# A ViT layer with experts: values projected by 128-token tiles and regrouped by SBUF transfers, query and key weights cast on ScalarE

## The edit

The values are projected over the five token tiles, in ten halves, where there were twelve. The results go to a new tile `v_rows`, which lies where the patches were, and ten transfers from SBUF to SBUF bring its rows to their places in `v_sb`; the first value product waits for all of them. The first expert is loaded after them. The eight casts of Wq and Wk go from VectorE to ScalarE, and the order of the pieces becomes: first the first half of both matrices, then the second. The query and key units begin with the first four rests in place; the last early one waits for all eight.

```diff
+        v_rows = sb("v_rows", [128, NT, 1024], f32, r_patch)
-        bv_sb = sb("bv_sb", [W3, 1024], f32)
+        bv_sb = sb("bv_sb", [128, 1024], f32)
-        W_PIECES = [(i, c, half) for i in (2, 0, 1) for c in range(DC) for half in range(2)]
+        W_PIECES = [(2, c, half) for c in range(DC) for half in range(2)]
+        W_PIECES += [(i, c, half) for half in range(2) for i in range(2) for c in range(DC)]
+        V_MOVES = [(t, a, max(s, ts), min(s + n, ts + tn)) for t, (ts, tn) in enumerate(TILES)
+                   for a, (s, n) in enumerate(AT) if max(s, ts) < min(s + n, ts + tn)]
...
# SyncE
-            sp.wait_ge(patch_mm, NT)
+            for t, a, first_row, end_row in V_MOVES:
+                sp.wait_ge(v_ready, 2 * (t + 1))
+                sp.dma_start(v_sb[first_row - AT[a][0]:end_row - AT[a][0], a, :],
+                             v_rows[first_row - TILES[t][0]:end_row - TILES[t][0], t, :]).then_inc(v_grouped, 16)
+            sp.wait_ge(v_grouped, 16 * len(V_MOVES))
             load_expert(0)
...
# GpSimd, per piece
-                pool.wait_ge(w_hi_ready, k + 1)
+                if i == 2:
+                    pool.wait_ge(w_hi_ready, k + 1)
+                else:
+                    pool.wait_ge(wqk_hi_ready, k - V_PIECES + 1)
...
# ScalarE
             copy_lnT(NT - 2)
-            copy_lnT(NT - 1)
+            for k in range(V_PIECES, len(W_PIECES)):
+                i, c, half = W_PIECES[k]
+                cols = slice(half * 512, (half + 1) * 512)
+                act.wait_ge(w_in[i], 16)
+                act.activation(w_hi[:, i, c, cols], w_raw[:, i, c, cols], ACT.Copy).then_inc(wqk_hi_ready, 1)
+                if k == V_PIECES + 2:
+                    copy_lnT(NT - 1)
...
# VectorE
-            for u in range(2 * len(AT)):
-                a, half = u // 2, u % 2
-                n = AT[a][1]
-                if V_PIECES + u < len(W_PIECES):
-                    weight_high(V_PIECES + u)
+            for u in range(2 * NT):
+                t, half = u // 2, u % 2
+                n = TILES[t][1]
                 dve.wait_ge(v_mm, u + 1)
-                dve.tensor_tensor(v_sb[0:n, a, half * 512:(half + 1) * 512], bank[V_BANKS[u % 3]][0:n, :],
+                dve.tensor_tensor(v_rows[0:n, t, half * 512:(half + 1) * 512], bank[V_BANKS[u % 3]][0:n, :],
                                   bv_sb[0:n, half * 512:(half + 1) * 512], ALU.add).then_inc(v_ready, 1)
...
# TensorE
-            for a in range(1, len(AT)):
-                project_v(a)
-            pe.wait_ge(w_lo_ready, len(W_PIECES))
+            for t in range(1, NT):
+                project_v(t)
+            pe.wait_ge(w_lo_ready, V_PIECES + 4)
             for u in range(EARLY):
+                if u == EARLY - 1:
+                    pe.wait_ge(w_lo_ready, len(W_PIECES))
                 project_qk(u)
...
# weigh_v(g)
-                if g >= 1:
+                if g == 0:
+                    pe.wait_ge(v_grouped, 16 * len(V_MOVES))
+                else:
                     pe.wait_ge(oT_lo_ready, g)
```

More of the change, by code:

```diff
@@ L189, in build @@
         sums_in = [sem(f"sums_in{i}") for i in range(3)]
+        v_grouped, wqk_hi_ready = sems("v_grouped wqk_hi_ready")
         (patch_mm, ln_T, v_mm, qk_mm, scores_mm, e_T, pv_mm, wo_mm, router_mm, count_mm, dispatch_mm, gate_mm,
@@ L279, in load_expert @@
                 sp.dma_start(w2_sb[e][:, :, :], w2[e].rearrange("(c p) n -> p c n", p=128)).then_inc(expert_in[e], 16)
-            sp.wait_ge(patch_mm, NT)
+            for t, a, first_row, end_row in V_MOVES:
[3 more added lines that the diff above has]
+            sp.wait_ge(v_grouped, 16 * len(V_MOVES))
             load_expert(0)
-            sp.wait_ge(v_mm, 2 * len(AT))
+            sp.wait_ge(v_mm, 2 * NT)
             sp.wait_ge(qk_mm, len(QK_UNITS))
@@ L321, in _ @@
             pool.wait_ge(const_in, 16)
-            pool.dma_start(bv_sb[:, :], bv.unsqueeze(0).to_broadcast([W3, 1024])).then_inc(bv_in, 16)
+            pool.dma_start(bv_sb[:, :], bv.unsqueeze(0).to_broadcast([128, 1024])).then_inc(bv_in, 16)
             pool.dma_start(bqk_sb[:, :, :], bqk).then_inc(bqk_in, 16)
@@ L900, in transpose_ln, with project_v @@
                 last.then_inc(ln_T, 1)
-            def project_v(a):
-                s, n = AT[a]
-                pe.wait_ge(lnT_lo_ready, (s + n - 1) // 128 + 1)
+            def project_v(t):
+                s, n = TILES[t]
+                pe.wait_ge(lnT_lo_ready, t + 1)
                 for half in range(2):
-                    u = 2 * a + half
+                    u = 2 * t + half
                     cols = slice(half * 512, (half + 1) * 512)
@@ L1102, in _ @@
                     pe.wait_ge(bf_ready, 7)
-                    pe.wait_ge(v_ready, 2 * len(AT))
+                    pe.wait_ge(v_ready, 2 * NT)
                     pe.wait_ge(qk0_ready, len(QK_UNITS) // 2)
```

## The program it belongs to

```python
h = tok(x)                                  # 16 images x (36 patches + class token) = 592 tokens, 256 wide
def attn(x):                                # x = layernorm(h), per image
    Q = (x @ Wq + bq).reshape(B, 37, 16, 64).transpose(0, 2, 1, 3)     # K and V likewise
    scores = einsum('bhid,bhjd->bhij', Q, K)                           # the band of 129 covers all 37
    return (softmax(scores) @ V).transpose(0, 2, 1, 3).reshape(B, 37, 1024) @ Wo + bo
h = h + attn(layernorm(h))
h = h + ffn(layernorm(h))                   # top 2 of 8 experts, at most 93 tokens each, gelu, gated sum
```

## The kernel as it stood

| | before |
|---|---|
| median of 3 runs, us | 202.67 (202.49 to 202.68) |
| the profiled execution's own time, us | 202.78 |
| its span in the trace, us | 201.0 |
| mean granted TensorE clock, share of full | 0.988 |
| TensorE matmuls busy | 186.9 us (93%) |
| VectorE, ScalarE, GpSimd busy | 122.0, 100.2, 86.4 us |
| the last chain's share by engine | PE 61%, DVE 11%, ACT 10%, DMA 9% |

### One profiled run, no edit

How to read it: one execution, slowest core, us unless ns; L and a number is a source line. 1 busy time by engine, 2 the same in 40 slices (tenths; PEclk the granted TensorE clock), 3 DMA queues, 4 the chain that set the end, 5 groups by cost and what they waited for, 6 DMA issues and landing times.

```text
span 201.0 us, 4224 instructions
## 1 busy us (share of the span) xinstructions
PE 186.9 (93%) x1587; PEld 164.2 (82%) x1587; DVE 122.0 (61%) x296; ACT 100.2 (50%) x353; POOL 86.4 (43%) x84
## 2 busy tenths in 40 slices
PE   7999899999998999989899999999999999999950
PEld 2676576689986988867688999999989999999940
DVE  0048699950036777787858768986467666655523
ACT  0160410036686566666886622833857665777300
POOL 1167367949404222345443122304134757495410
PEclk9999999999999999999999999999999999999995
DMA  5999991000000000094100019998009899220145
GB/s 191 367 387 345 333 375 35 0 0 3 0 2 3 0 3 2 0 330 140 70 39 3 0 27 382 302 384 284 2 3 315 261 322 382 42 36 3 16 97 168
DMA packets 16908, 28.41 MB, mean 141 GB/s; under 512 B 894, under 2 KB 12885, under 8 KB 16795
## 3 DMA queue, kind: packets, MB, share of 16 engines
q1 hardware_dynamic: 15408, 25.90, 37.5%
q0 software_dynamic: 1088, 1.32, 3.8%
q10 hardware_dynamic: 392, 0.92, 1.3%
HBM read 26.24 MB, written 1.90 MB: 140 GB/s over the span
## 4 chain that ended last, share of the span: by engine, by line
PE 61%; DVE 11%; ACT 10%; DMA 9%; issue 3%; SPq 2%; POOL 2%; DVEq 0%; POOLq 0%; ACTq 0%
PE bank L937 12%; PE bank L1180 12%; PE bank L1196 9%; ACT e_sb L454 7%; PE bank L1025 7%; DMA w_raw<-wv 6%; PE bank L1066 4%; PE bank L914 4%; PE bank L1006 3%; DVE w_hi L597 3%; PE bank L993 2%; DMA h_sb<-sums 2%; DMA sums<-y_sb,row_at 2%; DVE v_sb L619 1%; DVE neg_max L645 1%
## 5 line engine op out<-in xcount | busy, mean ns | idle before, releaser
L454 ACT ACTIVATE e_sb<-bank,neg_max 111x111 f32<-111x111 f32 (+1 forms) x96 | 31.7, 353 | 16.0 <-DVE neg_max L645 15.0
L353 POOL TENSOR_TENSOR e_sb<-e_sb,row_inv 111x444 f32<-111x444 f32 (+1 forms) x24 | 20.0, 843 | 39.1 <-DVE row_inv L664 39.1
L1180 PE MATMUL bank<-xe_sb,w 128*128 128x93 f32 x256 | 29.8, 275 | 0.0
L1180 PEld LDWEIGHTS bank<-xe_sb,w 128*128 128x128 f32 x256 | 29.2, 192 | 0.0
L385 POOL TENSOR_TENSOR w_lo<-w,w_hi 128x1024 fp32r<-128x1024 f32 x8 | 21.6, 2700 | 12.2 <-ACT w_hi L507 6.5
L937 PE MATMUL bank<-lnT_hi,w_hi 128*128 128x296 f32 x64 | 20.7, 324 | 1.2 <-DVE qT_sb L678 1.1
L507 ACT ACTIVATE w_hi<-w 128x1024 fp32r<-128x1024 f32 x16 | 16.0, 1050 | 9.4 <-PE bank L1196 9.4
L454 ACT ACTIVATION_READ_ACCUMULATOR e_sb<-bank,neg_max 111x1 f32 (+1 forms) x96 | 20.7, 216 | 0.0
L546 ACT ACTIVATE bank<-bank,b_sb 128x93 f32<-128x93 f32 x64 | 15.8, 313 | 6.8 <-PE bank L1180 6.8
L937 PE MATMUL bank<-lnT_hi,wqk_lo 128*128 128x296 f32 x64 | 19.2, 299 | 0.0
L395 POOL DMA_INDIRECT sums<-y_sb,row_at x7 | 11.2, 1595 | 18.5 <-DVE y_sb L851 11.0
(11 more groups left out here) (144 smaller groups left out, 451.0 us busy)
## 6 DMA issues: line engine op xcount, KB each, us to landing
w<-w SPq DMA_DIRECT2D x16, 1024.0 KB, 7.4
patches_sb<-patches SPq DMA_DIRECT2D x4, 384.0 KB, 7.5
w_raw<-wv SPq DMA_DIRECT2D x1, 1024.0 KB, 11.4
w_raw<-wq SPq DMA_DIRECT2D x1, 1024.0 KB, 14.9
w_raw<-wk SPq DMA_DIRECT2D x1, 1024.0 KB, 16.9
wo_sb<-wo SPq DMA_DIRECT2D x1, 1024.0 KB, 19.2
wT_sb<-wT ACTq DMA_DIRECT2D x2, 384.0 KB, 4.8
b_sb<-b SPq DMA_DIRECT2D x1, 744.0 KB
```

Of the source, the lines that this page charges most:

```text
L353: pool.tensor_tensor(e, e, row_inv[0:n, g % 2, b, :].unsqueeze(2).to_broadcast([n, 4, n]), ALU.mult).then_inc(norm_ready, 1)
L454: act.activation(e_sb[0:n, g % 2, b, j, 0:n], score_bank(g, b)[0:n, j * W3:j * W3 + n], ACT.Exp, bias=neg_max[0:n, g % 2, b, j:j + 1], acc ...
L1180: last = mm(bank[UP_BANKS[q]][:, k * CAP:(k + 1) * CAP], w1_sb[e][:, c, hc * 128:(hc + 1) * 128], xe_sb[:, c, e, :], start=c == 0, stop=c ...
```

## Forecast, written ahead of the run

TensorE was taken to bound the stretch from value projection to first scores: 2.9 us from 12 fewer matmuls plus the closed 0.33 us gap, together 3.2; 202.7 - 3.2 = 199.5, a little given back: 199.6 us, range 198.9 to 200.9.

## Measured

New time over old: 1.0388, so slower.

| | before | after |
|---|---|---|
| median, us | 202.62 (4 runs) | 210.44 (210.12 to 210.84, 4 runs) |
| ratio to before | 1 | 1.0388, 95% interval 1.0367 to 1.0408 |
| profiled execution, span in us | 201.0 | 208.3 |
| granted TensorE clock, mean | 0.988 | 0.968 |
| TensorE matmuls busy, us | 186.9 | 187.1 |

The kernel became 7.8 us slower; the forecast was 3.1 us faster.

What follows compares the result with a forecast made beforehand.

Steps and rivals of the forecast that it cites:

- over 20 us are left: Moves to `v_sb`: last tile's addition ends near 40 us, first value product some 62 us, so over 20 us spare.
- the expectation that TensorE would no longer wait in the value projection: Value projection: with eight casts off VectorE, TensorE's 0.33 us wait for a bias addition should close.
- Twelve matmuls fewer and the closed gap: Value projection: 12 of 72 matmuls removed, 2.9 us, and the 0.33 us gap closed; together 3.2 us.
- The eight casts on ScalarE: Wq and Wk casts: each about half of 1.05 us, eight some 4 us, from about 25 us on, off the path.
- the 12.3 us reckoned: GpSimd's rests: 6.15 us for four; begun near 26 us, four there near 32 and all eight near 39 us.
- starting with four of the rests: Start of query units: TensorE, reaching them near 39 us, wants only four rests, there near 32 us.
- The way to slower that the prediction named: SBUF moves slow or late: first value product waits some 7 us, ending near 206 us; chance of slower 0.04.

## Looking back

### Why the prediction was wrong

The main cause is the moves from SBUF to SBUF, which ran on few of the sixteen DMA engines. The prediction gave ten of them, 2.4 MB in all, over 20 us to spare before the first value product. They landed at 71.2 us, and that product waited 4.9 us and started 5.9 us later than before. With nothing changed but the cut of the moves, at multiples of 16 rows, the kernel took 203.4 us instead of 210.4.

**The step that failed first** is "over 20 us are left": it named the bytes of the moves and the time to spare, and gave the moves themselves no duration. They took 43 us, from the first issue at 28.0 to the last landing at 71.2 us. They have 111, 17, 94, 34, 77, 51, 60, 68, 43 and 37 rows, and the trace shows 27 GB/s at a DMA share of 0.06 to 0.07 from 56 us on, one engine of sixteen at work. The Trainium skill, page DMA: Bandwidth & Descriptors, section Why a DMA increments its semaphore by 16 and not by 1, says that a transfer uses the largest number of engines, up to 16, that divides the sizes of the slowest dimension of both sides, and that from a hardware queue, as SyncE's is (the profile lists these moves under `hardware_dynamic`), it is the lowest-numbered ones. The trace agrees: while the moves ran it has 592 packets of 4 KB and 43 under 512 B, and 43 is the sum of the engines that the rule gives to the ten moves (3, 1, 2, 2, 11, 3, 15, 4, 1 and 1). The one engine's worth at the end agrees too, and so does the cut at 16 rows, which removed the whole wait; which engines they were, no row names. By that rule 17, 37 and 43 rows go to one engine and 111 to three, and the first engine gets 37+17+47+17+7+17+4+17+43+37 = 243 of the 592 rows; at the trace's 27 GB/s its 1.0 MB is an estimate of 37 us, for the 43 us measured.

**The second step that failed** is the expectation that TensorE would no longer wait in the value projection once the eight weight casts had left VectorE. Before, it had waited 0.33 us there, for a bias addition behind such a cast. But those casts had also paced GpSimd, which subtracts their results to get the rests: its subtractions came in two runs of four with 1.2 us between them, and the five casts of the attention masks on VectorE, 2.3 us in all, mostly fell into the end of the first run and that pause. With ScalarE casting ahead, GpSimd ran for 10.03 us without a pause, right across the mask casts; these now took 5.3 us, and TensorE waited 2.8 us in the projection. The prediction worked out when the subtractions would end and not whom they would run beside. With the casts on ScalarE alone, and no moves, the kernel took 206.9 us for 202.7. The Trainium skill, page SBUF — State Buffer, section Who interferes with whom, has it that a cast by VectorE in a two-port mode and a GpSimd operation exclude each other for the whole instruction. The rows agree: a mask cast took up to 1.33 us beside GpSimd, about as long as one subtraction (10.03 / 8 = 1.25 us), and 0.58 us for all four `maskR` casts when GpSimd was idle; in which mode they ran, no row shows. The bias additions, which read PSUM, took 0.69 us either way.

**A third cost had no term**: idle TensorE lost its clock. Behind the wait for the moves it was granted 0.50, the 1.2 GHz level, and six matmuls of a query unit took 1.77 us for 1.08 before. The chain lost 1.8 us there, of which 0.4 came back by the end. Behind the mask stall 18 matmuls took 6.00 us, where they took 4.39 in a run whose clock stayed up.

**What held.** Twelve matmuls fewer and the closed gap were put at 3.2 us. With the moves spread and the mask casts behind the additions, the query units started 3.75 us earlier than before and the kernel took 198.6 us, 4.1 us less. Of that start 0.3 us was won before the projection: its second matmul began at 24.36 us for 24.70. The 0.4 us or so behind the start was not traced. The eight casts on ScalarE cost 0.54 us each, as reckoned. GpSimd's eight subtractions were quicker than the 12.3 us reckoned, 10.0 us; all were done by 36.2 us, before the query units began, so starting with four of the rests was not put to the test. The way to slower that the prediction named, a late end of the moves, is the one that came, and larger than the 206 us put on it; a slower kernel had been given a chance of 0.04.

The two losses do not add up. With the mask casts moved and the moves left, the kernel took 211.9 us: the query units began 4.8 us earlier than in the changed kernel, and all of it was spent waiting for the moves. With the moves spread and the masks left it took 203.4. Only both gave 198.6.

### What to carry to other kernels

Price a transfer by the rows that its busiest DMA engine carries, not by its bytes: before moving odd numbers of partitions, cut each move at a multiple of 16 (here that took 7.0 us off the kernel), and read the DMA share in the trace, where 0.06 means one engine. When a slow engine's work is fed faster, ask what it will now run beside: here GpSimd's subtractions, no longer paced, held up the VectorE casts that TensorE depended on. And a gain ahead of a wait is worth nothing until the wait goes; test the two together before judging either.

### What was not expected of the hardware

Moves on few engines hold up the queue that issues them: the issue of one took up to 7.5 us in the changed kernel and 7.9 with the mask casts moved, and at most 0.91 us when the moves were spread. A stall of TensorE of the same 2.8 us was followed by a fall of the clock in one execution and by none in another: 18 matmuls took 6.00 us in the changed kernel, and 4.39 with the moves spread.
